# A two-layer recurrent network in one launch: three more ternary blocks ahead of a loop, one gate moved, and the last norm rebuilt on eight banks

### What is the reference?

```python
xn = layernorm(x1)                                   # over 1024 features
rho = max|xn| / 127 per token;  q = round(xn / rho)  # 8-bit activations
dt, b, c = q @ ternary(W_dt), q @ ternary(W_x)       # each scaled by rho and the weight's scale
dt = clip(softplus(dt), 1e-3, 1);  alpha = exp(clip(dt * A, -10, 0))
h  = recurrence over tokens: h = alpha * h + ...dt * b
out = x1 + h * tanh(clip(c)) * silu(xn @ ternary(W_f))
```

### Which lines change?

Eight ternary blocks instead of five are made ahead of the first loop of `l1` steps, beginning one `ffn1` block earlier. The wait for the row of rho moves from ahead of the whole `l1` loop to its first product into bank 3, the bank from which that row is read. The eighth silu gate of the feed-forward result moves ahead of the last tanh on ScalarE; the attention product that needs it (`omm` 7) moves behind the first `ffn1` block of the next stage, which now waits for the evacuation of bank 2 and no longer for the last layer-1 gate. The norm of the last group is taken out of the 32-slot schedule: all four token tiles are transposed at once into the eight PSUM banks, statistics, maximum and minimum are read there, and scaled, normalised and quantised tiles are made from the same banks, with no second transpose.

```diff
-        SCALE_P, EARLY = 26, 5
+        SCALE_P, EARLY = 25, 8
+
+        def early_at(p):
+            n = p - SCALE_P - 1
+            return range(n, n + 1) if n < 4 else range(2 * n - 4, 2 * n - 2)
...
                             e.wait_ge(s_gate, k)
+                    if c == 0 and w == 3:
+                        e.wait_ge(s_rrow, g + 1)
                     src = X[g] if w == 3 else X[QS[g]]
...
                     if g > 1 and p == 0:
-                        e.wait_ge(s_gate, (g - 1) * DC)
+                        e.wait_ge(s_ct, (g - 1) * DC)
                     ffn1(g, p)
+                    if g > 1 and p == 0:
+                        omm(g - 1, 7, 7)
...
                 e.wait_ge(s_e3, 4 * g)
-                e.wait_ge(s_rrow, g)
                 e.wait_ge(s_gelu, (g + 1) * J)
...
                 omm(g, 6, 6)
-                omm(g, 7, 7)
-            for p in range(J):
-                ln2_at(G - 1, p)
-            e.wait_ge(s_e3, 4 * G)
+                if g == LG:
+                    omm(g, 7, 7)
+
+            e.wait_ge(s_gate, LG * DC)
+            e.wait_ge(s_silu, G * DC)
+            e.wait_ge(s_t, G * DC)
+            e.wait_ge(s_cast, G * DC)
+            for tt in range(TT):
+                for c in range(DC):
+                    m = e.matmul(ps[:, 1024 * tt + 128 * c:1024 * tt + 128 * (c + 1)], X[LG][:, c, tt * 128:(tt + 1) * 128], identb[:],
+                                 start=True, stop=True)
+                m.then_inc(s_tl, 1)
+
+            def last_back(tt, q):
+                e.wait_ge(s_xsl, tt + 1)
+                if q:
+                    e.wait_ge(s_bf, tt + 1)
+                    e.wait_ge(s_ql, tt + 1)
+                else:
+                    e.wait_ge(s_xnl, tt + 1)
+                src = (ql if q else xnl)[tt % 2]
+                for c in range(DC):
+                    m = e.matmul(ps[:, 1024 * tt + 128 * c:1024 * tt + 128 * (c + 1)], src[:, c * 128:(c + 1) * 128], identb[:],
+                                 start=True, stop=True)
+                m.then_inc(s_tq if q else s_tf, 1)
+
+            last_back(0, False)
+            for tt in range(1, TT):
+                last_back(tt, False)
+                last_back(tt - 1, True)
+                if tt == 2:
+                    e.wait_ge(s_bq, 1)
+                    e.matmul(bank(0), onesf[:], dgl[:], start=True, stop=True)._wait_ge(s_dgl, 1).then_inc(s_rhl, 1)
+            last_back(TT - 1, True)
+            e.wait_ge(s_bq, TT)
             e.wait_ge(s_rrow, G)
             for c in range(DC):
                 l1(G - 1, c)
...
+            def last_norm():
+                for tt in range(TT):
+                    e.bn_stats(bst[:, 12 * tt:12 * tt + 6], bank(2 * tt))._wait_ge(s_tl, tt + 1)
+                    n = dv(e.bn_stats(bst[:, 12 * tt + 6:12 * tt + 12], bank(2 * tt + 1)))
+                    e.tensor_reduce(amx[:, tt:tt + 1], pair(2 * tt), AxX, Alu.max)
+                    e.wait_ge(s_c, n)
+                    m = e.bn_aggr(mv[:, 2 * tt:2 * tt + 2], bst[:, 12 * tt:12 * tt + 12])
+                    m.then_inc(s_stl, 1)
+                    n = dv(e.tensor_reduce(amx[:, 4 + tt:5 + tt], pair(2 * tt), AxX, Alu.min))
+                mean, big, least = mv.rearrange("p (k two) -> p k two", two=2)[:, :, 0], amx[:, 0:4], amx[:, 4:8]
+                am, rec, sr, sb, nm = [amx[:, 8:12], amx[:, 12:16], lst[:, 0:4], lst[:, 4:8], rs4[:, 4:8]]
...
+                e.wait_ge(s_rsl, 2)
+                n3 = dv(e.scalar_tensor_tensor(nm, mean, -1.0, rs4[:, 0:4], Alu.mult, Alu.mult))
...
+                e.tensor_mul(sr, rec, rs4[:, 0:4])
+                e.tensor_mul(sb, rec, nm).then_inc(s_scl, 1)
...
+            def last_quant(tt):
+                if tt >= 2:
+                    e.wait_ge(s_tq, tt - 1)
+                e.tensor_scalar(ql[tt % 2][:], xsl[tt % 2][:], M23, M23, Alu.add, Alu.subtract)._wait_ge(s_xsl, tt + 1).then_inc(s_ql, 1)
+
+            def last_q_back(tt):
+                e.tensor_copy(X[QS[LG]][:, :, tt * 128:(tt + 1) * 128], pair(2 * tt).rearrange("p (c t) -> p c t", t=128))._wait_ge(
+                    s_tq, tt + 1).then_inc(s_bq, 1)
+
             for g in range(1, G + 1):
-                for p in range(J):
+                if g == G:
+                    ep(LG, 6, 6)
+                    ep(LG, 7, 7)
+                    l1_tail(LG - 1, DC - 1, rec_n)
+                    last_norm()
+                    last_quant(0)
+                    for tt in range(1, TT):
+                        last_quant(tt)
+                        last_q_back(tt - 1)
+                    last_q_back(TT - 1)
+                for p in range(J if g < G else 0):
                     if g > 1:
                         if p == 0:
                             l1_tail(g - 2, DC - 1, rec_n)
-                        if g <= G and p == 1:
+                        if p == 1:
                             ep(g - 1, 6, 6)
-                        if g <= G and p == 2:
+                        if p == 2:
                             ep(g - 1, 7, 7)
...
                     if g == 1 and p > SCALE_P:
-                        clip(32 + p - SCALE_P - 1)
+                        for b in early_at(p):
+                            clip(32 + b)
...
+            def last_scaled(tt):
+                if tt >= 2:
+                    e.wait_ge(s_ql, tt - 1)
+                e.activation(xsl[tt % 2][:], pair(2 * tt), Act.Identity, scale=lst[:, tt:tt + 1], bias=lst[:, 4 + tt:5 + tt])._wait_ge(
+                    s_scl, 1).then_inc(s_xsl, 1)
+
+            def last_normed(tt):
+                if tt >= 2:
+                    e.wait_ge(s_tf, tt - 1)
+                e.activation(xnl[tt % 2][:], pair(2 * tt), Act.Identity, scale=rs4[:, tt:tt + 1], bias=rs4[:, 4 + tt:5 + tt]).then_inc(s_xnl, 1)
+
+            def last_norm_back(tt):
+                e.activation(X[LG][:, :, tt * 128:(tt + 1) * 128], pair(2 * tt).rearrange("p (c t) -> p c t", t=128), Act.Copy)._wait_ge(
+                    s_tf, tt + 1).then_inc(s_bf, 1)
+
             for g in range(1, G + 1):
-                for p in range(J):
+                if g == G:
+                    for c in (5, 6, 7):
+                        cast(LG, c)
+                    vv = mv.rearrange("p (k two) -> p k two", two=2)
+                    e.activation(rs4[:, 0:4], vv[:, :, 1], Act.Ln, bias=c_eps)._wait_ge(s_stl, TT).then_inc(s_rsl, 1)
+                    e.activation(rs4[:, 0:4], rs4[:, 0:4], Act.Exp, scale=-0.5)._wait_ge(s_rsl, 1).then_inc(s_rsl, 1)
+                    e.wait_ge(s_f2, G * DC)
+                    last_scaled(0)
+                    last_normed(0)
+                    for tt in range(1, TT):
+                        last_scaled(tt)
+                        last_normed(tt)
+                        last_norm_back(tt - 1)
+                    last_norm_back(TT - 1)
+                    e.activation(rrow[:], bank(0), Act.Copy)._wait_ge(s_rhl, 1).then_inc(s_rrow, 1)
+                for p in range(J if g < G else 0):
...
                         e.wait_ge(s_scd, 3)
-                        tern(32 + p - SCALE_P - 1)
-                rho_out(g - 1)
+                        for b in early_at(p):
+                            tern(32 + b)
+                if g < G:
+                    rho_out(g - 1)
...
                     if g == 1:
                         for b in tern_at(s, 1):
                             tern(32 + b)
+                    if g < G and s == DC - 1:
+                        silu(g, 7, 5)
                     e.activation(cbuf[k % 2][:], cbuf[k % 2][:], Act.Tanh, bias=bx[:, 8 + s:9 + s])._wait_ge(s_ct, k + 1).then_inc(s_tanh, 1)
...
-                if g < G:
-                    silu(g, 7, 5)
```

More of the change, by code:

```diff
@@ L98, in build_core @@
         qt = at("qtok", YT + 3 * 2048, [128, D], BF16)
+        LG = G - 1
+        xsl = [at("xsl%d" % k, Y + 4096 * k, [128, D], F32) for k in range(2)]
+        xnl = [at("xnl%d" % k, ZU + 4096 * k, [128, D], BF16) for k in range(2)]
+        ql = [at("ql%d" % k, ZU + 4096 * (2 + k), [128, D], BF16) for k in range(2)]
+        dgl = at("diagl", ZU + 4096 * 4, [128, GW], F32)
+        lst = at("lnsmall", ZU + 4096 * 5, [128, 64], F32)
         xr = [at("xring%d" % k, YX + 2048 * k, [128, GW], F32) for k in range(3)]
@@ L179, in build_core @@
         s_t2, s_t3, s_e2, s_e3, s_rrow = sem("xn1_tr"), sem("q_tr"), sem("xn1_evac"), sem("q_evac"), sem("rho_row")
+        s_tl, s_stl, s_rsl, s_scl, s_dgl = sem("last_tr"), sem("last_stat"), sem("last_rstd"), sem("last_scalars"), sem("last_diag")
+        s_xsl, s_xnl, s_ql, s_tf, s_tq = sem("last_scaled"), sem("last_norm"), sem("last_q"), sem("last_norm_tr"), sem("last_q_tr")
+        s_bf, s_bq, s_rhl = sem("last_norm_back"), sem("last_q_back"), sem("last_rho")
         s_l1 = sem("l1_mm")
@@ L804, in _ @@
             rec_n = 0
-            for g in range(1, G + 1):
-                for p in range(J):
+            def last_norm():
[9 more added lines that the diff above has]
```

(28 more changed lines are left out.)

### What does the profiler show before the change?

One profiled execution on the slowest core, in us unless ns is written; L12 is line 12 of the kernel. 1 busy time (PEld: TensorE's weight loads), 2 busy tenths in 40 slices (PEclk: granted clock), 3 DMA queues, 4 the chain that ended last, 5 costly groups with the idle time before them and its releaser, 6 DMA issues.

```text
span 1019.4 us, 11936 instructions; the slowest of 8 cores (1008.0 to 1019.4 us)
## 1 busy us (share of the span) xinstructions
PE 815.6 (80%) x3974; PEld 383.1 (38%) x3974; DVE 677.9 (66%) x1142; ACT 651.1 (64%) x829; POOL 94.6 (9%) x118
## 2 busy tenths in 40 slices
PE   1476569899796899887999999989999996467760
PEld 1352224444243444333454444435444442333220
DVE  5747659833785288979431688873248989539994
ACT  5678768956686767666495545648745455546651
POOL 0024400010200000111100001120000111000000
PEclk9999879999898999999899999989999998569895
DMA  8994149689977136663400112340002223001111
GB/s 236 350 343 141 62 126 329 217 273 306 288 247 207 43 72 151 127 167 73 114 1 1 11 26 58 62 94 1 2 1 31 49 45 68 26 1 19 23 21 21
DMA packets 41739, 112.93 MB, mean 111 GB/s; under 512 B 4240, under 2 KB 19344, under 8 KB 40400
## 3 DMA queue, kind: packets, MB, share of 16 engines
q1 hardware_dynamic: 31664, 84.91, 26.9%
q0 software_dynamic: 10016, 27.27, 13.6%
HBM read 94.34 MB, written 17.83 MB: 110 GB/s over the span
## 4 chain that ended last, share of the span: by engine, by line
PE 43%; issue 21%; ACT 17%; DMA 7%; DVE 6%; SPq 2%; POOL 1%; DVEq 0%; ACTq 0%; POOLq 0%
PE ps L384 14%; PE ps L420 12%; PE ps L394 10%; PE ps L482 3%; DMA stage<-w2p 3%; DMA w1f<-w1p 2%; ACT stage L920 2%; ACT hq L926 2%; ACT absdump L855 1%; SPq L272 1%; DMA w1f<-l1p 1%; ACT x1n L986 1%; DMA stage<-l1p 1%; ACT xslot L994 1%; ACT w1f L920 1%
## 5 line engine op out<-in xcount | busy, mean ns | idle before, releaser
L420 PE MATMUL ps<-xslot,l1q 128*128 128x512 bf16 x1024 | 235.9, 389 | 40.4 <-ACT l_gt L1055 21.2
L384 PE MATMUL ps<-xslot,w1q 128*128 128x512 bf16 x1024 | 246.0, 396 | 16.1 <-DVE w1q L656 8.6
L394 PE MATMUL ps<-hq,w2q 128*128 128x512 bf16 x768 | 170.5, 380 | 0.0
L420 PEld LDWEIGHTS ps<-xslot,l1q 128*128 128x128 fp8e4 x1024 | 99.6, 100 | 170.4 <-issue 61.8
L384 PEld LDWEIGHTS ps<-xslot,w1q 128*128 128x128 fp8e4 x1024 | 100.6, 101 | 138.9 <-issue 45.6
L926 ACT ACTIVATE hq<-ps,vp 128x512 bf16<-128x512 f32 x128 | 87.7, 693 | 68.1 <-PE ps L384 67.8
L394 PEld LDWEIGHTS ps<-hq,w2q 128*128 128x128 fp8e4 x768 | 75.4, 98 | 91.6 <-issue 1.6
L1048 ACT ACTIVATE l_al<-l_al 128x512 f32<-128x512 f32 x32 | 20.2, 630 | 123.2 <-DVE l_al L705 123.2
L1089 POOL DMA_DIRECT2D outT<-l_c x32 | 28.2, 881 | 586.8 <-DVE l_c L739 586.8
L920 ACT ACTIVATE stage<-stage,scl 128x1024 int32<-128x1024 f32 x51 | 57.3, 1142 | 21.6 <-DMA stage<-w2p 18.5
L694 DVE SCALAR_TENSOR_TENSOR l_z<-ps,scl,rhorow 128x512 f32<-128x512 f32 x32 | 23.8, 743 | 58.5 <-PE ps L420 58.5
(11 more groups left out here) (174 smaller groups left out, 1262.0 us busy)
## 6 DMA issues: line engine op xcount, KB each, us to landing
stage<-w2p SPq DMA_DIRECT2D x58, 512.0 KB, 6.6
w1f<-w1p SPq DMA_DIRECT2D x8, 2048.0 KB, 39.5
w1f<-l1p SPq DMA_DIRECT2D x29, 512.0 KB, 10.5
stage<-l1p SPq DMA_DIRECT2D x25, 512.0 KB, 6.0
outT<-l_c POOLq DMA_DIRECT2D x33, 256.0 KB, 5.0
xtile<-x SPq DMA_DIRECT2D x16, 512.0 KB, 15.4
xring<-xT POOLq DMA_DIRECT2D x27, 256.0 KB, 4.2
outT<-xring POOLq DMA_DIRECT2D x27, 256.0 KB, 3.6
```

Source lines behind the costliest of these rows:

```text
L384: m = e.matmul(bank(b), w1q[p][:, c * 128:(c + 1) * 128], X[g][:, c, :], start=(c == 0), stop=(c == DC - 1))
L394: m = e.matmul(bank(b), w2q[j][:, c * 128:(c + 1) * 128], hq[j][:], start=(j == 0), stop=(j == J - 1))
L420: m = e.matmul(bank(w), l1q[4 * c + w][:, d * 128:(d + 1) * 128], src[:, d, :], start=(d == 0), stop=(d == DC - 1))
```

### How fast was the old version?

| | before |
|---|---|
| time, median of 3 (lowest to highest) | 1023.09 us (1020.71 to 1023.82) |
| profiled execution: time, span of its slowest core | 1020.95 us, 1019.4 us |
| TensorE busy over the span | 815.6 us (80%) |
| VectorE busy | 677.9 us (66%) |
| ScalarE busy | 651.1 us (64%) |
| 860 to 900 us of the span: TensorE busy, granted clock | 15.71 of 40 us, 0.50 |
| 560 to 790 us of the span: TensorE busy, granted clock | 223.15 of 230 us, 0.99 |

### What happened to the run time?

Faster: a run takes 1.0% less time than it did.

The changed kernel takes 1012.36 us (median of 4 executions, 1011.06 to 1041.34) against 1023.13 us for the kernel before; the ratio is 0.9895, with a 95% interval of 0.9875 to 0.9914, so 9 to 13 us are gained.

The account below looks back on a forecast made before the run. TensorE was taken to set the time in most of the span, but the three changed places to be waits on ScalarE and VectorE. The gains summed to about 14 us, giving 1009 us, range 1002 to 1016 us.

Parts of the forecast that it names:

- The largest term: Last norm, before the last loop: rebuilt, first product at 899.7 us instead of 907.2, 7.5 us gained.
- The forecast length of the chain: Last norm: statistics, maximum and minimum about 15 us, small operations 1.7 us, ScalarE's tiles with last transposes and copies some 16 us.
- VectorE finishes the previous step's tail first and begins some 2 us earlier: Head of the last norm: VectorE does the previous step's tail before the statistics, beginning some 2 us earlier than now.
- The ternary blocks: First loop, eight blocks ahead: about 4 us gained in step 6, half a microsecond more with one load wait fewer.
- The step without ternary work: First loop, step 6: no ternary blocks left with eight ahead, about 4 us gained; steps 0 to 5 hardly shrink.
- The sentence on the load wait: First loop: one load wait fewer with eight blocks ahead, half a microsecond gained.
- The wait for rho: Dropping this wait gives about 0.5 us in each of two stages.
- The gate between the stages: Stage boundaries: FFN begins some 3.8 us earlier, the last cast only about 2 us earlier; 1 us gained for both boundaries together.
- The warning: Stage boundaries: the next norm's transposes still wait for the last cast; TensorE idles there instead and may fall to half clock.
- The slower case that the prediction named: Idle moves to both stages' transposes, clock falls, VectorE's PSUM reductions take half as long again, norm gains nothing: about 1027 us.

### Why was the prediction right, and where its terms were not?

The prediction was 1009 us, 1002 to 1016, by a sum of 14 us; 1012.36 us came, 10.8 us gained. The largest term was right in size. Of the others one was too large, one had the wrong sign and one was too small, and that these errors partly cancel is luck.

The main cause of the gain is the last norm on eight banks. With the old norm put back alone into the changed kernel, the ratio to the kernel before rose from 0.9907 to 0.9979, which is 7.4 us of the 9.5 us that the change gained on that chip. The prediction gave it 7.5 us, and the size is right, but partly for another reason. The forecast length of the chain held: statistics, maximum and minimum were put at 15 us and took 14.2, the small operations at 1.7 and took 2.4, ScalarE's tiles with the last transposes and copies at 16 and took 15.6. The Trainium skill, page VectorE: DVE Perf Modes, section The perf-mode tier table, says that a reduction runs at the one basic rate from either memory; the trace agrees, 1.21 us for 1024 elements from PSUM and 1.22 us from SBUF.

The step "VectorE finishes the previous step's tail first and begins some 2 us earlier" failed. The last sum of the gate now stands ahead of the tail and waited 3.77 us for the load of its residual. From the third layer-1 loop to the last one 5.4 us were gained (163.6 to 158.2 us) and not 7.5: the new norm itself gave 6.4 to 6.5 us there, and the moved silu gate took 1.1 us of it. With the tail put ahead of that sum the stretch shrank by another 1.3 us on every core. What was missing came back in a place that the prediction did not look at: on six of eight cores TensorE's granted clock was 1.00 and no longer 0.50 when the last loop began, and the loop was 1.9 us shorter than in the kernel before and 1.5 us shorter than in the changed kernel with the old norm. Nearly all of that lies ahead of the loop's first layer-1 gate, which comes 10.0 to 10.3 us after the loop's start on those six cores and 11.6 to 13.2 us after it on every core of those two kernels. In the kernel before and in the changed one TensorE had been mostly idle for the 30 us ahead; the new norm ends with transposes close behind one another. The Trainium skill, page TensorE: Matmul & The Clock Gate, section Part 1: The HAM clock gate, says that the low clock is the state without work and that activity lifts it; the trace agrees so far, with 0.85 and then 1.00 in the two rows of windows around the loop's start on one core. On the other two cores the clock rose too and fell back 0.7 us before the loop, and with the tail put first it fell on all eight cores just after the loop had begun, so that the kernel took 1012.29 us and nothing was won. Why it falls in one case and not in the other is not shown.

The ternary blocks were forecast at 4.5 us, 4 of them from a step without ternary work and 0.5 from one load wait fewer. The step without ternary work came as forecast, 12.6 us for 17.2. The sentence on the load wait was wrong, and the term with it. ScalarE waits for weights that come by DMA into two buffers; with eight blocks ahead these waits were not fewer; they came one step earlier, and that step grew from 17.0 to 18.2 or 19.6 us. With five blocks put back alone the kernel took 1013.56 us against 1012.34, so the blocks are worth about 1 us in time, 1 to 3 us in the traces. With a third buffer for the last loads the waits fell to a third of a microsecond, both long steps to about 17 us, and the kernel took 1008.1 us: the loads had taken most of the gain.

The wait for rho was put at 0.5 us in each of two stages. For the second and the third loop that is right: in the changed kernel with the eighth silu gate alone put back behind the last tanh, the stretch from the norm's first transposes to the next loop differs from the kernel before by this wait alone, and it takes 60.25 us against 60.84. But the same wait stood ahead of the first loop too, and there the prediction gave it nothing. With five blocks put back, what lies between the last FFN block and the first layer-1 gate of that loop differs from the kernel before by this wait alone, and it takes 14.3 us against 17.5: 1.6 us by the wait itself, and as much again because on six of eight cores TensorE's granted clock fell to 0.50 as the loop began, and now stays at 1.00. No run put this wait back alone; its share of the whole time is read from the traces.

The gate between the stages was counted at 1 us gained in all, because the last cast would come 2 us earlier, with the warning that the transposes wait for it and the clock may fall. The warning came true: the FFN starts 3.7 us earlier, the transposes wait 3.9 us, and the block behind them runs at the half clock (3.62 us for 1.89). Of the 2 us only about 1 came: in the median of the cores the transposes start 18.9 us after the last `ffn2` block's start for 20.1 before, and only 0.4 us earlier than with the gate put back. Moved ahead of the last tanh, the silu gate waits 1.34 us on ScalarE for a buffer and runs there, so that the last layer-1 gate (the silu of the product in bank 3) comes 1.9 us later, 8.77 us after that start for 6.88, and what follows it on ScalarE and VectorE comes later too. From the second loop's start to the third's 187.0 us remained 187.0, although the rho wait is gone from it. With the silu gate put back alone that stretch took 185.7 us, the stretch to the last loop 157.1 us instead of 158.2, and the kernel 1009.48 us, so this part of the change gains nothing and costs 2.4 us in the traces, 2.8 us in time with intervals that overlap. The slower case that the prediction named was half right: the idle did move and the clock did fall there, but VectorE's reductions were not longer than forecast.

As an estimate from the runs on one chip: the norm 7.4 us, the blocks 1.2, the gate 2.8 lost, together 5.8 of 9.5 us; the 3.7 us left over are about what the traces give for the wait for rho, 3.2 us at the first loop and 0.6 at each of the two others.

Left open: when the first loop starts, counted from the start of the kernel, differs by up to 14 us between the cores of one execution, so that a difference of 2 to 4 us in the medians between the one trace of the kernel before and the others is not attributed.

### What carries over to other kernels?

When an engine's wait is taken away, ask what the next item in its list waits for: here TensorE began 3.7 us earlier and stood still 3.9 us later, at the half clock. When an instruction is moved forward in an engine's list, ask what it waits for, since everything behind it waits too: the silu gate, with 1.34 us of waiting and 0.6 of work, made the last step 1.9 us longer. When work is pulled ahead of a loop that is fed by a small ring of buffers, the loads must be able to keep up: three more blocks were worth about 1 us with two buffers, and one more buffer brought 1.3 to 3.5 us more in the traces. Put work that depends on a late load behind work that does not, and time the whole stretch to the end: a start that came 1.3 us sooner was paid back by the clock.

### What did the runs show of the hardware that was not expected?

The start of a loop that is bound elsewhere can hang on TensorE's clock. In the last loop VectorE read the first product after 1.7 to 1.9 us where the granted clock stayed at 1.00, and after 2.9 to 3.6 us where it was 0.50 or fell to it. From the loop's start to its first layer-1 gate 10.0 to 10.3 us passed on every core of the first kind, in all traces, and 11.3 to 13.2 us on every core of the second; from there to the last gate nearly every core took 80.6 to 80.9 us. The clock can rise during the transposes ahead of the loop and fall again within 1 us of the loop's start, on either side, as on two cores of the changed kernel and on all eight with the tail put first. The same program waits for its staged weights between 0.9 and 6.3 us a core in one execution, so one trace of one core is no measure of such a loop.
